# Two half-offset streams of four samples in a decoder kernel, and two groups of layers in one region

**Trace summary.** How to read it: one execution, slowest core, us unless ns; L and a number is a source line. 1 busy time by engine, 2 the same in 40 slices (tenths; PEclk the granted TensorE clock), 3 DMA queues, 4 the chain that set the end, 5 groups by cost and what they waited for, 6 DMA issues and landing times. The chain is left out here.

```text
span 2759.2 us, 34637 instructions
## 1 busy us (share of the span) xinstructions
PE 2002.0 (73%) x13731; PEld 1422.7 (52%) x13731; DVE 1337.6 (48%) x2563; ACT 674.2 (24%) x1041; POOL 267.2 (10%) x260
## 2 busy tenths in 40 slices
PE   7788687878785770458888888888668686868692
PEld 3555565656564330336656656656545454545461
DVE  6888544444446338745325343344243535353445
ACT  2222132323232228002212312212103030303132
POOL 0344200000000004110000000000100101010104
PEclk9998788888887785679999999999866767676796
DMA  4000313131311000020000000000130000000233
GB/s 156 0 1 1 113 69 107 74 108 74 104 76 34 0 0 0 0 96 2 1 8 2 1 9 1 1 9 1 29 110 1 22 0 22 0 22 0 66 108 115
DMA packets 66136, 106.39 MB, mean 39 GB/s; under 512 B 13895, under 2 KB 48030, under 8 KB 66014
## 3 DMA queue, kind: packets, MB, share of 16 engines
q1 hardware_dynamic: 53775, 85.44, 9.0%
q10 hardware_dynamic: 9170, 10.84, 1.4%
q0 software_dynamic: 3072, 8.39, 1.0%
HBM read 52.30 MB, written 52.35 MB: 38 GB/s over the span
## 5 line engine op out<-in xcount | busy, mean ns | idle before, releaser
L1434 POOL TENSOR_TENSOR sq_out<-S,q 128x512 f32<-128x512 f32 x64 | 89.4, 1402 | 189.1 <-ACT S L1416 189.1
L1366 PE MATMUL banks<-work,minus_same_block 128*128 128x512 f32 x128 | 73.8, 660 | 39.5 <-DVE work L1319 39.5
L348 DVE TENSOR_REDUCE second_q_tok<-banks 128x4 f32<-128x512 f32 (+1 forms) x96 | 90.5, 1016 | 15.3 <-PE banks L196 15.0
L103 ACT ACTIVATE second_xT<-banks 128x512 f32<-128x512 f32 x24 | 14.3, 597 | 326.1 <-PE banks L96 326.1
L357 DVE RECIPROCAL second_r<-banks 128x256 f32<-128x256 f32 x32 | 56.1, 1752 | 74.7 <-PE banks L273 74.7
L137 POOL TENSOR_TENSOR second_rstd<-second_mv,minus_half 128x2 f32<-128x2 f32 x24 | 16.5, 689 | 761.6 <-DVE second_mv L128 761.6
L96 PE MATMUL banks<-ident,third_x 128*128 128x128 f32 x96 | 22.6, 380 | 93.1 <-DVE third_x L1800 77.7
L1455 PE MATMUL banks<-ident,gmax 128*1 128x128 f32 x5 | 1.7, 331 | 111.0 <-DVE gmax L1550 51.7
L1416 ACT ACTIVATE S<-work 128x512 f32<-128x512 f32 x64 | 40.4, 631 | 155.1 <-DVE work L1327 155.1
L1369 PEld LDWEIGHTS banks<-v,spread 128*128 128x128 f32 x256 | 53.3, 208 | 39.1 <-issue 34.8
L137 POOL TENSOR_TENSOR first_rstd<-first_mv,minus_half 128x2 f32<-128x2 f32 x32 | 22.1, 689 | 526.6 <-DVE first_mv L128 526.6
(11 more groups left out here) (490 smaller groups left out, 4890.6 us busy)
## 6 DMA issues: line engine op xcount, KB each, us to landing
rows<-zero_rows SPq DMA_DIRECT2D x4, 9728.0 KB, 30.6
xr<-rows SPq DMA_DIRECT2D x47, 128.0 KB, 2.0
rows<-yr SPq DMA_DIRECT2D x47, 128.0 KB, 1.7
first_mask_u<-in_mask SPq DMA_DIRECT2D x16, 240.0 KB, 4.3
first_maskT_u<-in_maskT SPq DMA_DIRECT2D x8, 480.0 KB, 7.0
w2e<-in_w2e ACTq DMA_DIRECT2D x1, 2304.0 KB, 20.4
xT_all<-in_xT SPq DMA_DIRECT2D x4, 512.0 KB, 6.6
x_all<-in_x SPq DMA_DIRECT2D x1, 2048.0 KB, 13.8
```

The costliest lines, as they stand in the source:

```text
L348: dve.tensor_reduce(dst, src, X, ALU.max, negate=True).then_inc(g(L + "_mx", s), 1)
L1366: pe.matmul(b.pst[:, bank, :], lhsT=b.minus_same_block[:, :], rhs=b.work[:, c, :], start=True, stop=False, skip_group_check=True)
L1434: pool.tensor_tensor(two(b.sq_out[:, c, :]), b.S[:, h, 2 * i:2 * i + 2, :], wide(at(b.q0, h, n)), ALU.mult).then_inc(g("s_q", n), 1)
```

**Starting point.**

- median of the runs: 2764.38 us
- the profiled execution, its time: 2760.97 us
- its span: 2759.2 us
- TensorE matmul busy: 2002.0 us (73%)
- TensorE weight load busy: 1422.7 us (52%)
- VectorE busy: 1337.6 us (48%)
- ScalarE busy: 674.2 us (24%)
- GpSimd busy: 267.2 us (10%)
- four turns of group 1: 321.7 to 873.0 us
- opening and four turns of group 2: 1199.0 to 1986.5 us
- opening and four turns of group 3: 1986.5 to 2576.0 us
- routed experts: 2576.0 to 2759.2 us

**Task.**

```python
def norm(y): return (y - mean(y)) / sqrt(var(y) + 1e-5)      # over the 256 features

x                                    # 8 samples x 256 tokens x 256 features, float32
# group 0: gated recurrent state scan; x = norm(x + ...)
# group 1 ("first"): bidirectional attention flow with the context; linear + LoRA;
#                    block attention; 16-head cross attention with a per-head mask
# quantised gated FFN (whole tensor scales)
# group 2 ("second"): 16-head causal attention, value width 64; 16-head cross attention;
#                     FFN with ternary weights (1024 wide)
# group 3 ("third"): 16-head attention with rotary positions; cross attention of width 256;
#                    mixture of 16 experts, top 2, plus 2 shared experts
# every layer: x = norm(x + layer(x)) (post-norm)
```

**Change tried.** Each of two streams (`s` = 0, 1, on the same banks as before) takes samples s, s+2, s+4, s+6 one after another, with no loop and no barrier between them. Sample n is placed at `(n // 2) * period + (n % 2) * period / 2`, where `period` is a sum of lengths in microseconds written in the source, 86.6 for group 1 and 226.6 for groups 2 and 3. Every step of every engine's program gives its place in time, and `in_order` writes the steps into the engine's queue in the order of their places; semaphores are as before, now counted on over the samples of a stream and shared between layers. Groups 2 and 3 become one region, in which a sample runs all six layers. The openings become steps of the same regions. The ternary weights are rounded by GpSimd instead of VectorE. The two shared experts get buffers of their own; the sixteen routed experts' weights take the room of group 2's weights, and their load is issued once the last samples' ternary layer is done. `b.x[n]` is now a view of `x_all`, so samples are no longer copied in and back; in the state scan the two copies per step go too. In the flow layer the loop over features becomes the outer one. The masks of group 1 are converted in four pieces instead of two.

```diff
-def side_by_side(programs):
-    live = list(programs)
-    while live:
-        for p in list(live):
-            if next(p, "end") == "end":
-                live.remove(p)
+def in_order(programs):
+    live = [[next(p), n, p] for n, p in enumerate(programs)]
+    while live:
+        first = min(live, key=lambda e: (e[0], e[1]))
+        place = next(first[2], "end")
+        if place == "end":
+            live.remove(first)
+        else:
+            first[0] = max(place, first[0])
...
+class Sample:
+    def at(self, name, n):
+        semaphore, first, total, last = self.find(name)
+        return self.turn * total + first + n
...
-def norm_pe(pe, g, b, s, L, bank):
-    pe.wait_ge(g(L + "_x", s), TILES)
+def norm_pe(pe, g, b, s, L, bank, at):
+    yield at
+    pe.wait_ge(g(L + "_x", s), g.at(L + "_x", TILES))
...
+def enter_pe(pe, g, b, s, bank, at, last):
+    yield at
+    if g.turn:
+        pe.wait_ge(g(last, s), g.before(last))
...
-                pe.wait_ge(g(L + "_o", s), u)
+                pe.wait_ge(g(L + "_o", s), g.at(L + "_o", u))
...
         def finish(n):
-            s = n % SB
-            link(dve.tensor_copy(b.x[s][:, :, :], tokens(n)))
-            norm_dve(dve, link, g, b, s, f"L0a{n}", 3, half=True)
-            dve.wait_ge(g(f"L0a{n}_x", s), TILES)
-            link(dve.tensor_copy(tokens(n), b.x[s][:, :, :]))
+            straight(norm_dve(dve, link, Sample(g, n, 0), b, n % SB, f"L0a{n}", 3, 0, half=True))
...
-    b.x = pair("x", [P, TILES, D])
+    b.x = [b.x_all[:, n * TILES:(n + 1) * TILES, :] for n in range(NB)]
...
+        flow = 1.4
+        flow_end = flow + FLOW
+        linear = flow_end + NORM
+        linear_end = linear + 1.8
+        attention = linear_end + NORM
+        attention_end = attention + BLOCK_ATTENTION
+        heads = attention_end + CROSS
+        heads_end = heads + h.length
+        period = heads_end + NORM
+        place = lambda n: (n // SB) * period + (n % SB) * period / 2
...
+        causal = 1.4
+        causal_end = causal + CAUSAL + h2a.length
+        cross = causal_end + CROSS
+        cross_end = cross + h2x.length
+        ternary = cross_end + NORM
+        ternary_end = ternary + 14.6
+        rotary = ternary_end + NORM
+        rotary_end = rotary + ROTARY + h3a.length
+        context = rotary_end + NORM
+        context_end = context + 6.3
+        shared = context_end + NORM
+        period = shared + SHARED + 1.5
+        place = lambda n: (n // SB) * period + (n % SB) * period / 2
...
+            def pool_first(pool):
+                yield -10
+                clear_spares(pool, b, g("cleared"))
+                yield 20
+                pool.wait_ge(g("gammas"), 1)
+                link = Chain(pool, g("pool_chain"))
+                for n, w in enumerate((f1, f2)):
+                    link(pool.tensor_scalar(w, w, gam[:, n:n + 1], ROUND, ALU.mult, ALU.add))
+                    link(pool.tensor_scalar(w, w, -ROUND, 1.0, ALU.add, ALU.min))
+                    pool.tensor_scalar(w, w, -1.0, None, ALU.max).then_inc(g("quantised"), 1)
...
+                for s in range(SB):
+                    gn = Sample(g, NB - SB + s, NB // SB - 1, LAST)
+                    sp.wait_ge(gn("L2f_out", s), gn.at("L2f_out", 1))
+                for dst, name in ((b.w13e[:, :, :, 0:FF3], "w1e"), (b.w13e[:, :, :, FF3:FF2X], "w3e")):
+                    sp.dma_start(dst, by_chunk(experts(name, 0, NE))).then_inc(b.experts_in, 16)
...
-                @block.tensor
-                def _(pe):
-                    side_by_side([pe_program(pe, s) for s in range(SB)])
...
-        with nc.Fori(0, NB // SB) as i:
-            region(nc, turn(i))
...
+            @block.tensor
+            def _(pe):
+                in_order([pe_first(pe)] + [pe_program(pe, n) for n in range(NB)])
...
+        region(nc, body)
```

More of the change, by code:

```diff
@@ new lines, in straight @@
+def straight(program):
+    for place in program:
+        pass
+PER_SAMPLE = {"ctx": 32, "mask_in": 48, "scattered": 64, "L1x_mask": 4,
[4 rows of a table added]
+PER_SAMPLE.update({f"{L}_{n}": u for L, u in (("L1x", 2), ("L2x", 2), ("L2a", 4), ("L3a", 4))
+                   for n in ("s", "st", "pv", "o")})
+PER_SAMPLE.update({f"{L}_{n}": m for L in ("L1x", "L2x") for n, m in (("mx", 4), ("e", 2))})
+OF_LAYERS = ("out", "var", "rstd", "x", "xt", "xT")
+OF_HEADS = ("q", "k", "v", "kTp", "qTp", "s", "mx", "mT", "qm", "st", "e", "pv", "o")
@@ new lines, with per_sample, counted_on @@
+FIRST = {"layers": ("L0x", "L0f", "L1a", "L1x"), "heads": ("L1x",)}
+LAST = {"layers": ("L2a", "L2x", "L2f", "L3a", "L3x", "L3f"), "heads": ("L2a", "L2x", "L3a")}
+def per_sample(name):
+    return PER_SAMPLE.get(name, TILES if name.endswith("_x") else 1)
+def counted_on(layers, heads):
+    orders = {kind: layers for kind in OF_LAYERS}
+    orders.update(xt=("in",) + layers[:-1], xT=("in",) + layers[:-1])
+    orders.update({kind: tuple(L for L in layers if L != "L3f") for kind in ("var", "rstd")})
+    orders.update({kind: heads for kind in OF_HEADS})
+    table = {}
+    for kind, order in orders.items():
+        counts = [per_sample(f"{L}_{kind}") for L in order]
+        for k, L in enumerate(order):
+            table[f"{L}_{kind}"] = "layer_" + kind, sum(counts[:k]), sum(counts), sum(counts[:k + 1])
+    return table
@@ new lines, with __init__, find, __call__ @@
+class Sample:
+    def __init__(self, g, n, turn, group=None):
+        self.g, self.n, self.turn = g, n, turn
+        self.counts = counted_on(**group) if group else {}
+    def find(self, name):
+        count = per_sample(name)
+        return self.counts.get(name, (name, 0, count, count))
+    def __call__(self, name, s):
+        return self.g(self.find(name)[0], s)
+    def at(self, name, n):
+        semaphore, first, total, last = self.find(name)
+        return self.turn * total + first + n
+    def before(self, name):
+        semaphore, first, total, last = self.find(name)
+        return (self.turn - 1) * total + last
@@ L154, in __init__ @@
         self.out_bank = 3 if halves == 1 else 2
+        self.score, self.max, self.again, self.exp, self.value, self.output = places
+        self.second = self.units * (self.score + self.max)
+        self.third = self.second + 2.2
+        self.unit = self.again + self.exp + self.value + self.output
+        self.last = self.third + self.units * self.unit
+        self.length = self.last + (5.1 if halves == 1 else 7)
     def sees(self, t, k):
@@ L227, in heads_pe @@
         last.then_inc(g(L + "_s", s), 1)
[L228 to L231 removed]
+    yield at + h.second
+    pe.wait_ge(g(L + "_mx", s), g.at(L + "_mx", h.maxes * h.units))
     slots_pe(pe, g, b, s, L, "q", 0).then_inc(g(L + "_mT", s), 1)
[L233 to L234 removed]
     for u, chunks in enumerate(h.chunks):
+        yield at + h.third + u * h.unit
+        if u == 0:
+            pe.wait_ge(g(L + "_qm", s), g.at(L + "_qm", 1))
         if u >= 1:
[L237 removed]
+            pe.wait_ge(g(L + "_o", s), g.at(L + "_o", u))
         for n, c in enumerate(chunks):
@@ L272, in heads_pe @@
                             weights = b.ones[0:ks, 0:SLOT]
-                        last = pe.matmul(ps[j * SLOT:(j + 1) * SLOT, bank, at + first:at + SEQ], lhsT=weights,
+                        last = pe.matmul(ps[j * SLOT:(j + 1) * SLOT, bank, lo + first:lo + SEQ], lhsT=weights,
                                          rhs=b.PT[s][0:ks, j, (n + k) * SEQ + first:(n + k + 1) * SEQ],
@@ L276, in heads_pe @@
         last.then_inc(g(L + "_pv", s), 1)
-        yield
-    pe.wait_ge(g(L + "_o", s), h.units)
+    yield at + h.last
+    pe.wait_ge(g(L + "_o", s), g.at(L + "_o", h.units))
     if h.halves == 1:
@@ L284, in heads_pe @@
         last.then_inc(g(L + "_ot", s), 1)
-        yield
-        pe.wait_ge(g(L + "_on", s), 1)
+        yield at + h.last + 2.1
+        pe.wait_ge(g(L + "_on", s), g.at(L + "_on", 1))
         for c in range(DC):
@@ L291, in heads_pe @@
         last.then_inc(g(L + "_ont", s), 1)
-        yield
-        pe.wait_ge(g(L + "_oT", s), 1)
+        yield at + h.last + 3.3
+        pe.wait_ge(g(L + "_oT", s), g.at(L + "_oT", 1))
         nC, oT = DC, b.oT[s]
@@ L621, in flow_pe, with flow_act @@
     last.then_inc(g("L0x_hq", s), 1)
[L622 to L626, removed]
+    for f, feat in enumerate((xT, b.hqT[s], b.xhq[s], b.xhc[s])):
+        yield at + (8.8, 10.5, 12.2, 13.9)[f]
+        if f == 1:
+            pe.wait_ge(g("L0x_hqT", s), g.at("L0x_hqT", 1))
+        if f >= 2:
+            pe.wait_ge(g("L0x_f", s), g.at("L0x_f", f - 1))
+        for t in range(TILES):
             for i in range(DC):
                 last = pe.matmul(ps[:, 0, t * D:(t + 1) * D], lhsT=feat[:, i, t * P:(t + 1) * P],
-                                 rhs=b.w["L0x"][:, 2 * f + i, :], start=(f + i == 0), stop=(f == 3 and i == 1),
+                                 rhs=b.w["L0x"][:, 2 * f + i, :], start=(f + i + t == 0), stop=(f == 3 and i == 1),
```

(111 more changed lines are left out.)

1107 lines of the change are left out of this document (525 added, 582 removed), and 4 rows, old and new, of the table PER_SAMPLE.

**Forecast.** TensorE was taken to bound the rewritten stages. From 2764 us, savings of 178 in groups 2 and 3, 93 in group 1 and 6 in the scan gave about 2490 us, range 2400 to 2600.

**After the run.** Change in run time: +5.4%.

The kernel after takes 2911.18 us (median of 4 runs, 2906.88 to 2914.82), the kernel before in the same comparison 2761.99 us: a ratio of 1.0545, with a 95% interval of 1.0516 to 1.0575. It is slower by about 149 us.

What follows compares the result with a forecast made beforehand.

Steps and rivals of the forecast that it cites:

- one stream's matmuls fill the other's waits: Groups 2 and 3: a stream half a sample behind fills TensorE's waits; two samples take 262 us, with 7% gaps.
- the clock: Third group: if its granted clock of 0.68 rises towards the second's 0.94, its 102 us of TensorE work fall to perhaps 85.
- The ends: Groups 2 and 3: one stream runs alone for half a period at both ends, bound by latency, about 135 us each.
- The openings of 25 and 30 us: Openings of the groups, mostly loading: their 25 and 30 us vanish behind compute.
- The scan: State scan, with VectorE and TensorE both busy: it loses two copies per step, 6 us in all.
- The experts' load: Load of the experts' weights, moved behind the last ternary layer: it fits in the last half period.
- The way to slower: Wrong places leave TensorE at one stream's semaphore while the other is ready: periods 340 and 140 us, about 2980 us; slower 0.04.

**Why the prediction was wrong.**

**The direction.** 2490 us was forecast, 2911 measured, 5.4% slower than before. The main cause of the slowdown is the lag of half a sample. With the two streams, the one shared region and everything else kept, but the lag reduced from a half to a tenth of a period, the kernel took 2760.16 us, a ratio to the kernel before of 1.0003 (0.9993 to 1.0012). At a quarter it took 2788.64 us. Between a tenth and a half the lag costs 122.7 us in groups 2 and 3 (1503.4 against 1380.7): 4 x 12.6 us of a longer period and 72.4 us of longer ends, where one stream is alone. In group 1 it costs 23.2 us (589.2 against 566.0), all of it at the ends, as the period is 2.7 us shorter there.

**The step that failed: "one stream's matmuls fill the other's waits".** The prediction put a period of two samples at 245 us of TensorE work and 7% of gaps, 262 us, from the busy times of 159.5 and 101.8 us in the two groups before. It took 350.4 us. This single term, times the 3.5 overlapped periods, is 3.5 x 88 = 309 us, and explains the region of groups 2 and 3: 1,200 forecast, 1503 measured. In group 1 the period was 107 forecast, 136 measured, and the group 475 forecast, 589 measured. TensorE was idle for 71.4 us of a period of groups 2 and 3, against 69.4 us for two samples before, at a lag of a tenth for 63 us, at a quarter for 60 us. No lag that was tried brought the gaps near the 17 us that were assumed. A sample that runs alone in the new program takes 262.8 us, so the kernel before, at 165 us a sample, already had most of what overlap gives. What was left idle were moments in which neither sample had a step ready, or in which the ready one stood behind another in an engine's queue; a lag moved these moments and took away at most 9 of 69 us in groups 2 and 3, and 4 of 31 us in group 1.

An example of both kinds is in the middle of the kernel after. Columns of the timeline: start, length, engine and line, the operation, and in brackets how long the engine was idle before it and for whom. First TensorE, then VectorE, then ScalarE:

```profile
1790.52 0.62 PE L295 MATMUL banks<-causalTb,identb 128*128 128x128 bf16 x8
1792.75 2.79 PE L375 MATMUL banks<-last_PT,last_vw 128*32 128x256 f32 x32 [1.60 <-ACT last_PT L423]
1795.31 1.50 PE L375 MATMUL banks<-last_PT,ones 128*32 128x256 f32 x16
1796.74 2.09 PE L319 MATMUL banks<-last_kT,last_qT 16*128 16x256 f32 x16
...
1788.91 0.69 DVE L460 TENSOR_TENSOR last_oT<-banks,last_r 128x512 f32<-128x512 f32 x1
1789.52 2.28 DVE L450 TENSOR_REDUCE last_q_tok<-banks 128x8 f32<-128x2048 f32 x1
...
1791.18 1.51 ACT L423 ACTIVATE last_PT<-banks 128x1024 f32<-128x1024 f32 x2 [9.73 <-PE banks L295]
```

TensorE stands for 1.60 us, to 1792.75, for one stream's exponential (L423 of ScalarE). The other stream's next scores (L319) wait only for a reduction that ends at 1789.52 + 2.28 = 1791.80. For the first 0.65 us neither stream has work; for the last 0.95 us one has, but its matmul is written behind the other's. The fixed order was not varied by itself, so how the 71 us divide between the two kinds is not settled.

**The step that went the other way: the clock.** The prediction counted on a busier TensorE raising the third group's clock of 0.68 towards the second's 0.94, which was to save 16 us of a period. The measured clock over a period was 0.79, below the 0.83 that 191.1 us at 0.94 and 139.6 us at 0.68 average to, and TensorE's busy time for two samples went from 261.3 to 277.5 us. With two levels only, 1.2 and 2.4 GHz, a clock of 0.79 over 348.9 us is 147 us at the lower level, where before it was 23 + 89 = 112 us.

That dense steps of one group now meet waits of the other is not the main reason. At a lag of a tenth, where the two streams are in the same group most of the time, the busy time is already 274.7 us and the clock 0.81, so 13.4 of the 16.2 us are there. In a stretch of that run in which both streams are in the second group's layers, the clock is 0.88, where the second group before had 0.94:

```profile
1910.90:2076.30 165.40, 137.49 (x1395) 99.47 (x1393) 63.23 (x96) 35.32 (x47) 3.34 (x5) 0.88 0.00 1
```

Nor is all of the longer busy time the mean clock: with a lag of half a period and 20 us more, one period ran at 0.84 with 269.3 us of busy time, 8 us above the kernel before at 0.83. Single operations went both ways. The first matmuls of the ternary layer (columns: operation, busy us, mean ns; the kernel before in one turn, the kernel after in one period, a lag of a tenth in one period):

```profile
L452 PE MATMUL banks<-second_xT,f 128*128 128x256 f32 x64 | 14.3, 382 | 1.4 <-ACT second_xT L103 1.4
```

```profile
L561 PE MATMUL banks<-last_xT,room 128*128 128x256 f32 x64 | 18.5, 460 | 1.4 <-ACT last_xT L189 1.4
```

```profile
L561 PE MATMUL banks<-last_xT,room 128*128 128x256 f32 x64 | 17.3, 436 | 1.4 <-ACT last_xT L189 1.4
```

They got slower by 4.2 us, of which 3.0 us are there at a tenth. The projections of the causal layer took 14.1 + 10.0 = 24.1 us in the kernel before, 21.5 us in the kernel after and 27.7 us at a tenth:

```profile
L469 PE MATMUL banks<-av,second_xT 128*128 128x512 f32 x32 | 14.1, 592 | 0.0
...
L469 PE MATMUL banks<-aqk,second_xT 128*128 128x512 f32 x16 | 10.0, 781 | 1.4 <-ACT second_xT L103 1.4
```

```profile
L578 PE MATMUL banks<-room,last_xT 128*128 128x512 f32 x48 | 21.5, 597 | 1.4 <-ACT last_xT L189 1.4
```

```profile
L578 PE MATMUL banks<-room,last_xT 128*128 128x512 f32 x48 | 27.7, 732 | 1.4 <-ACT last_xT L189 1.4
```

What lengthened the busy time in all of the new program's runs stays open. The Trainium skill, page "TensorE: Matmul & The Clock Gate", section "What's actually happening", says that the low rate is the default and that activity releases it. The trace agrees: the last half of the region, with one stream alone, ran at 0.62, and at 0.89 once matmuls whose result nothing reads filled its waits. That the mean clock of two interleaved groups would rise did not follow from it.

**The ends.** The prediction priced each of the two halves in which one stream is alone at 135 us, and the first loads at 12 us more, 282 us together. They took 152.0 us with the loads (6.4 us to the first layer's first matmul) and 119.9 us, 271.9 us together. The sum was nearly right because one half was priced too low and the other too high. The comparison was not right: ends pay only if the middle becomes faster by more than they cost, and the middle became slower.

**What held.** The openings of 25 and 30 us did go behind compute: the first layer's first matmul starts 6.3 us after the start of the region with the lag at a tenth. That region of groups 2 and 3 is 1380.7 us, which is four periods of 337.8 us and a rest of 29.5 us, against 54.6 us of openings and four pairs of turns of 330.6 us before. But the period grew by 7.2 us and the lag left its rest, so the 54.6 us went into 28.8 + 29.5. Which part of the new program costs the 28.8 us is not shown: neither a lag of nothing nor the fixed order by itself was run. The scan gained 10 us for the 6 forecast. The experts' load, issued at 2609.6 us, added nothing to the routed stage (182.9 against 183.2 us).

**The way to slower** was named, TensorE standing at one stream's semaphore while the other is ready, with periods of 340 and 140 us and 2980 us, at a chance of 0.04. The periods came out at 350 and 136 us; that the named mechanism did all of it is not shown, as the example above has both kinds of waiting. The chance was far too small: no row showed that the idle time of two interleaved samples could be filled by the same two samples in another phase, and that step was taken as given.

**What to carry to other kernels.**

Two streams whose waits are already interleaved gain little by being shifted against each other for its own sake: the same two programs have the same steps ready, only at other moments. Here four different lags left 60 to 74 us of TensorE idle time in a period of groups 2 and 3, which had 69 us before. Before counting on filled gaps, subtract what the present overlap already fills, which a run with one sample at a time shows (here 262.8 us alone, 165 us a sample as it was). A lag of a fraction of a period is paid at the start and at the end, at the speed and the clock of one stream alone: from a tenth to a half of a period the ends grew by 72.4 us. With four periods that is a large share, so keep the lag as short as it is useful.

**What was not expected of the hardware.**

Two groups that ran at a granted clock of 0.94 and 0.68 by themselves ran at 0.79 as one program, less than their average over time, at nearly the same share of busy time (277.5 of 348.9 us against 261.3 of 330.7 us); most of the longer busy time is there with both streams in the same group too (274.7 us, at 0.81), and its cause is open. And matmuls that nobody needs, put into the waits of one lonely stream, shortened that stretch from 119.9 to 107.3 us.
